# Mask matmuls in the two row halves of the array, with a new order of items

**Profiler page.** The page is one execution under the profiler, slowest core; times in us unless marked ns, Lnnn a source line. Parts: engine busy times, 40 slices in busy tenths (PEclk is TensorE's granted clock), DMA queues, the critical chain, the costliest instruction groups (busy, mean ns, idle before and its releaser), DMA issues.

```text
span 486.9 us, 8478 instructions; the slowest of 8 cores (480.0 to 486.9 us)
## 1 busy us (share of the span) xinstructions
PE 430.0 (88%) x3082; PEld 186.4 (38%) x3082; DVE 331.1 (68%) x595; ACT 264.6 (54%) x386; POOL 137.7 (28%) x222
## 2 busy tenths in 40 slices
PE   6686867588999899999999969999999999989992
PEld 5354523323444544544444434334333323322131
DVE  3897899977888855743665286778778676676132
ACT  4653243377778685464255335412222787879971
POOL 4377630002434430200410431564343213030011
PEclk9786759779999999999999978999999999999997
DMA  7766469420503000000000541767152100000000
GB/s 204 258 195 192 137 149 321 167 68 11 123 5 66 4 3 1 1 3 0 0 1 0 159 101 53 204 196 159 31 176 81 64 4 1 2 3 1 2 22 22
DMA packets 30512, 38.81 MB, mean 80 GB/s; under 512 B 3516, under 2 KB 24896, under 8 KB 29568
## 3 DMA queue, kind: packets, MB, share of 16 engines
q1 hardware_dynamic: 29416, 37.76, 27.8%
q10 hardware_dynamic: 1056, 0.52, 0.4%
HBM read 27.98 MB, written 10.09 MB: 78 GB/s over the span
## 4 chain that ended last, share of the span: by engine, by line
PE 43%; issue 6%; ACT 5%; DVE 5%; POOL 4%; DMA 3%; SPq 0%; POOLq 0%; DVEq 0%; ACTq 0%
PE PS L622 7%; PE PS L817 5%; PE PS L742 4%; PE PS L596 4%; PE PS L754 4%; PE PS L806 4%; PE PS L807 3%; PE PS L569 3%; ACT probs L937 3%; DVE nmax L1122 2%; PE PS L553 2%; PE PS L709 1%; PE PS L548 1%; PE PS L775 1%; PE PS L743 1%
## 5 line engine op out<-in xcount | busy, mean ns | idle before, releaser
L1122 DVE TENSOR_REDUCE nmax<-PS 128x2 f32<-128x1024 f32 (+3 forms) x152 | 171.9, 1163 | 30.0 <-PE PS L583 14.1
L937 ACT ACTIVATE probs<-PS 128x1024 f32<-128x1024 f32 (+1 forms) x160 | 143.2, 939 | 56.0 <-DVE PS L1139 38.8
L569 PE MATMUL PS<-kst,qst 48*128 48x512 bf16 (+3 forms) x384 | 63.2, 350 | 19.6 <-ACT probs L937 7.5
L596 PE MATMUL PS<-qst,kst 50*128 50x512 bf16 (+3 forms) x384 | 55.1, 337 | 8.5 <-ACT probs L937 4.0
L622 PE MATMUL PS<-probs,vb 128*9 128x512 f32 (+3 forms) x512 | 55.2, 514 | 2.7 <-ACT probs L937 1.5
L1434 POOL TENSOR_SCALAR_AFFINE_SELECT probs<-probs 128x256 f32<-128x256 f32 x64 | 25.3, 409 | 83.4 <-ACT probs L937 82.5
L1139 DVE TENSOR_TENSOR PS<-PS,biasT 128x512 f32<-128x512 f32 x64 | 36.6, 623 | 12.7 <-PE PS L596 12.6
L1323 POOL TENSOR_TENSOR st<-st,const 128x4 f32<-128x4 f32 x34 | 23.9, 712 | 75.5 <-ACT zb L950 49.0
L569 PEld LDWEIGHTS PS<-kst,qst 48*128 48x128 bf16 x384 | 19.7, 97 | 59.6 <-issue 19.2
L596 PEld LDWEIGHTS PS<-qst,kst 50*128 50x128 bf16 x384 | 15.2, 94 | 60.5 <-issue 21.6
L1451 POOL TENSOR_TENSOR t<-t,biasT 128x512 f32<-128x512 f32 x22 | 27.9, 1272 | 35.3 <-DVE t L1300 25.8
(11 more groups left out here) (255 smaller groups left out, 600.5 us busy)
## 6 DMA issues: line engine op xcount, KB each, us to landing
biasT<-scratch_weights SPq DMA_DIRECT2D x64, 128.0 KB, 3.6
qst<-scratch_parts SPq DMA_DIRECT2D x24, 192.0 KB, 3.5
kst<-scratch_parts SPq DMA_DIRECT2D x24, 192.0 KB, 4.6
biasT<-in_rel_t SPq DMA_DIRECT2D x2, 1024.0 KB, 10.0
scratch_parts<-q SPq DMA_DIRECT2D x5, 384.0 KB, 4.2
scratch_parts<-k SPq DMA_DIRECT2D x5, 384.0 KB, 3.6
scratch_parts<-q SPq DMA_DIRECT2D x5, 256.0 KB, 4.2
scratch_parts<-k SPq DMA_DIRECT2D x5, 256.0 KB, 2.3
```

The lines of the kernel that those rows point to most:

```text
L569: mm = nc.tensor.matmul(PS[:, place + i, c - keys:c], stack_of(m.qst, i)[:, s, hl // 2, qt * 128:(qt + 1) * 128], stack_of(m.kst, i)[:, s, ...
L596: mm = nc.tensor.matmul(PS[:, ring + i, c:c + T - q0], stack_of(m.kst, i, ROWS + MAX_PARTS)[:, u % 2, hl // 2, kt * 128:(kt + 1) * 128], s ...
L937: act.activation(probs[:, n % 4, :, 0:w], PS[:, r:r + 2, 0:w], ACT.Exp, scale=1.0 if a == 0 else RSQ8).then_inc(free, 2)
L1122: dve.tensor_reduce(m.nmax[:, s, qt].rearrange("p (n i) -> p i n", i=2) [:, :, heads[0] // 2:heads[-1] // 2 + 1], PS[:, place:place + 2, 0 ...
```

**Timings so far.**

| what | value |
|---|---|
| time, median of 3 runs (lowest to highest) | 490.01 us (489.61 to 491.4) |
| profiled execution's own time | 488.93 us |
| its span, slowest core (all cores) | 486.9 us (480.0 to 486.9) |
| TensorE matmul busy | 430.0 us, 88%, 3082 instructions |
| VectorE busy | 331.1 us, 68% |
| ScalarE busy | 264.6 us, 54% |
| GpSimd busy | 137.7 us, 28% |
| mean granted TensorE clock of the slowest core | 0.935 |
| chain that ended last, by engine | TensorE 43%, issue 6%, ScalarE 5%, VectorE 5%, GpSimd 4%, DMA 3% |

**Reference program.**

```python
logits = x @ gate_w.T + gate_b
top = jnp.argmax(logits, axis=-1)
onehot = jax.nn.one_hot(top, N_EXPERTS, dtype=x.dtype)       # N_EXPERTS = 4
h = jax.nn.relu(jnp.einsum('btd,ehd->bteh', x, W1) + b1)     # 4 x 512 hidden features
y = jnp.einsum('bteh,edh->bted', h, W2) + b2
return jnp.einsum('bted,bte->btd', y, onehot)
```

**Patch.** The bf16 mask matmuls of an item's two tiles move behind both f32 matmuls and use rows 0 to 63 and rows 64 to 127 of the array, each with 64 rows of "only" and "others". For that the one-hot values stand twice, in columns 0 to 3 and 64 to 67 of a new 68-column tile "chosen", which GpSimd clears at the start; "ohT" transposes 68 columns in place of 4, VectorE writes one-hot minus 1 to 68 partitions, and "only" has its rows twice. TURNS is another string of the same length: 361 of its 668 places have another letter. Only three of its seven lines are shown.

```diff
 TURNS = (
-    "ccccCcCccCcCCmcmmCcmCmmccmMCmcmMMCmMCMmMCmMCmMMMssMmsmsmmpmsspsMmmMpmspMMMpmMmCMsMMssMmMsMppSSSpSSPS"
+    "cccccCcCccCCCmmmcCcmCmmccmCMmcmMMMCMCMmMmCMMmMMmMCmssCmssmpssppmsspmMMpmMsmmmsMssmMMMmMMpMSpSSSpSPSm"
...
-    "ScDCCcDSSSPDCccCcccDCPcDSSPcDSPPCPCCDDCCcCmCcccmCCCdcCCcccccCcccccccddcccmmdCdCmmdcccccmcCcCcmddmmmc"
+    "SPDcCcSDCcDPSScCcDccCPcDScCSPSPCPDPDCDCCcCmCcccmCCCdcCcCccccCccccccccddCccdmmmdcccCCcCcmmdcccmddcmmm"
...
-    "sMPMssDMspsMspsMspssPpMssppssspspSSpSSPSSPSpSPSSPcSPSPSScPSPSDPDPCCC"
+    "MPsMDsMspsMspsMspsPspMssppssspsSpSSpSPSSPSpSPSSPcSPSPSCScSPDSPPDPCCC"
 )
...
+        self.chosen = sb(f"chosen{b}", [128, TT, 64 + E0])
...
-                        mm = nc.tensor.transpose(bank[0:E0, t * 128:(t + 1) * 128], m.g0[:, 2, t, :], ident[:])
+                        mm = nc.tensor.transpose(bank[0:64 + E0, t * 128:(t + 1) * 128], m.chosen[:, t, :], ident[:])
...
                     for i in range(2):
                         nc.tensor.matmul(PS[:, r + i, :], up0[:, 2 * n + i, :], m.z2T, start=True, stop=False)
-                        mm = nc.tensor.matmul(PS[:, r + i, :], only[:, expert, :], m.others[:], start=False,
-                                              stop=True)
+                    for i in range(2):
+                        mm = nc.tensor.matmul(PS[:, r + i, :], stack_of(only, i, 64)[:, expert, :],
+                                              stack_of(m.others, i, 64), start=False, stop=True)
                     mm.then_inc(sem["full"], 1)
...
-                    dve.tensor_tensor(g0[:, 2], g0[:, 0], gm[:, 1].unsqueeze(2).broadcast_to((128, TT, E0)),
-                                      ALU.is_equal).then_inc(e["onehot"], 1)
+                    for place in (0, 64):
+                        last = dve.tensor_tensor(m.chosen[:, :, place:place + E0], g0[:, 0],
+                                                 gm[:, 1].unsqueeze(2).broadcast_to((128, TT, E0)), ALU.is_equal)
+                    last.then_inc(e["onehot"], 1)
...
-                    dve.tensor_scalar(m.others[0:E0], bank[0:E0], 1.0, None, ALU.subtract).then_inc(free, 2)
+                    dve.tensor_scalar(m.others[0:64 + E0], bank[0:64 + E0], 1.0, None, ALU.subtract)\
+                        .then_inc(free, 2)
...
+                pool.memset(m.chosen[:], 0.0)
...
-        one_expert=np.repeat((np.arange(128)[:, None] == np.arange(E0)[None]).astype(f)[:, :, None] * f(-MASKED), 128,
+        one_expert=np.repeat((np.arange(128)[:, None] % 64 == np.arange(E0)[None]).astype(f)[:, :, None] * f(-MASKED), 128,
```

More of the change, by code:

```diff
@@ L94 @@
 TURNS = (
-    "ccccCcCccCcCCmcmmCcmCmmccmMCmcmMMCmMCMmMCmMCmMMMssMmsmsmmpmsspsMmmMpmspMMMpmMmCMsMMssMmMsMppSSSpSSPS"
-    "PsmsPmsmsMmpsmsmSpSpSSPSPpsSPsmmPmspssmPMspSMpmSSpSMMmPSmSPmsMPsMsMspsmsmpSMSPpMmSpSPSSmPsmMPssPMsps"
-    "mMsMpMMpSpSMcMSScmmMmPSSPMScMPScmSSPPSScssPPcsspPcssdMCcCpMMpssdcCpdCssdcCMppsscSSpdcSdSpcdCcdcccPPS"
-    "ScDCCcDSSSPDCccCcccDCPcDSSPcDSPPCPCCDDCCcCmCcccmCCCdcCCcccccCcccccccddcccmmdCdCmmdcccccmcCcCcmddmmmc"
-    "dcccccCccccccdCdmmcmdccccccMMdccCMdMMcdccmCddCMMcCMDDcCCCCCCmCDCMCMCCmCDmmmDCMCCCCmsDDsMDsMspMMCCCCC"
-    "CCCmsCpDsMsDsmMpmsmpmsDpsmCspsmspmsCCCCCCCCsMpMDSMpMSSDmSPSCMSPpSMPSmSDSmPSmCCCCCCCCPSPMSMSCPmMSMSMP"
-    "sMPMssDMspsMspsMspssPpMssppssspspSSpSSPSSPSpSPSSPcSPSPSScPSPSDPDPCCC"
+    "cccccCcCccCCCmmmcCcmCmmccmCMmcmMMMCMCMmMmCMMmMMmMCmssCmssmpssppmsspmMMpmMsmmmsMssmMMMmMMpMSpSSSpSPSm"
+    "sPsmPmsMpssmMmsSpSpSPSSPspSPsmmPmspPmMsssMSpmSpmMSSmPMSmPSmpsMsPMsmPspsMMspSmSpmSMpSPSmSPsmMPssPMsps"
+    "mMMspMpMSSpMcSMScmMPmmPSScMMSPScmMSSPPScSssPPcsspPcsdCcCspMdcpCssdpCcsMdsCcssppCMpcpdCSSdcSSPcddccSc"
+    "SPDcCcSDCcDPSScCcDccCPcDScCSPSPCPDPDCDCCcCmCcccmCCCdcCcCccccCccccccccddCccdmmmdcccCCcCcmmdcccmddcmmm"
+    "dcccCccccccccdmmdccdcmcdMMccccCcCMdMMMdcccCdCcMmdCMmcCCCCCDMMDCCmCmDDMCmMDCCCCCCCCmsDDsmsDMCspMMCCCC"
+    "CCCCmspDsMsDmsmpCMmpmssDpssmpsmspsmCCCCCCCCMspMDSMpMSSDSmPSMSPpSCMPSmSDSmPmSCCCCCCCPSPCMSMSPmMMSSPMs"
+    "MPsMDsMspsMspsMspsPspMssppssspsSpSSpSPSSPSpSPSSPcSPSPSCScSPDSPPDPCCC"
 )
```

**Effect.** Change in run time: +0.52%.

The changed kernel takes 493.22 us (median of 6 runs, 492.4 to 493.77) beside 490.04 us for the kernel before (6 runs, 489.61 to 491.4): ratio 1.0052, 95% interval 1.0033 to 1.0072. It is slower by about 2.5 us by the ratio; the two medians lie 3.2 us apart. Executions in which one die ran slower at a lower clock are left out of all ratios, medians and tables here.

A forecast was written before the change was run, and what follows sets the result against it. The prediction took TensorE to set the pace where the mask matmuls run, but not early, where only the new order acts. Sum: 490.0 - 1.8 (masks) - 1.0 (order) = 487.2 us, 8 times in 10 between 482.5 and 492.5 us.

The forecast's parts named there:

- The masks' stretch is bound by TensorE: From 220 to 260 us, TensorE busy 39.78 of 40 us, so time taken off it there should come off the end.
- Two half-row masks run at once: In the mask matmuls, two on half of the rows each overlap, so 16 pairs hold TensorE for half, 3.4 us less.
- Each pair pays 0.10 us once, so 1.8 us come off: At the 16 mask pairs, changing to half rows costs 1.6 us back of 3.4 us; net 1.8 us off.
- The order gains 1 us, since TensorE has large gaps early: New turns, between 60 and 120 us and before: TensorE idle 16 us there; 1 us gained, 2 to 4 us possible either way.
- The way to slower: First 120 us: VectorE's maxima fed later, TensorE idle 4 us more, pairs' gain eaten, 494 us; slower by over 0.5%: 0.22.
- The extra memsets and the second comparison cost nothing that matters: Tiny VectorE comparison per batch, off TensorE's busy path, and two GpSimd memsets at the start: small added work.
- The range, 482.5 to 492.5 us: Whole kernel's time, held to fall in this range 8 times in 10, around 487.2 us.

**Why the prediction was wrong.**

The change made the kernel slower, 493.2 us where 487.2 us were forecast, and the main cause is the new order of items. With the new order alone the kernel took 494.6 us, 1.0063 of the kernel before (1.0033 to 1.0093); with only turns 33 to 107 of the new order, and the half-row masks, it took 493.5 us (1.0058); with the old order in the first 148 turns, and the new one and the half-row masks behind them, it took 490.9 us (1.0006). Those 75 turns, in which the first row maxima and scores run, leave TensorE at the low one of its two clock levels for 11 us more in each core (72 against 61 us, mean over cores and runs). In every kernel that was run, a core whose clock was low for one us more ended 0.2 to 0.3 us later, and 11 us at 0.24 to 0.30 make 2.6 to 3.3 us, which is about the loss (2.5 us by the ratio of the times). That the low clock costs time, and does not only go with it, one trace shows outright: of eight cores that had taken the same 45.5 us for the 85 turns before, three had the low clock for 3.4 us where TensorE sets the pace, and they alone took 1.5 us longer for the next 92 turns (89.5 against 87.9 us). That the same holds in those 75 turns is worked out from the cores' spans; no run changed the clock there without adding work.

Point by point:

- **The masks' stretch is bound by TensorE.** Right: TensorE is busy 39.8 of 40 us from 220 to 260 us before and 39.7 after.
- **Two half-row masks run at once.** Right: a pair holds the array for 0.23 us, about as long as one mask did (0.21 us).
- **Each pair pays 0.10 us once, so 1.8 us come off.** Mis-sized. A pair pays to enter the half rows and again to leave them, by 0.10 us each; a row of the kernel before, quoted with the forecast, had it, in a first f32 matmul after half-row scores that is 1.12 us long where others are 1.02. An item with a whole-array matmul behind it takes 2.14 us after and 2.15 us before. At full clock, over 14 of the 16 pairs, the masks gave 0.2 us with the old order and 1.0 us with the new one, where 7 pairs in place of 4 have half-row scores behind them.
- **The order gains 1 us, since TensorE has large gaps early.** This is the step that failed: in place of 1 us gained the order alone cost 1.6 to 4.6 us. It had no row under it, and it looked at TensorE's idle time, where the row of 60 to 120 us had a clock of 0.80 beside it that was not used. Idle time was not what moved: on the slowest core from 60 to 120 us TensorE's fell from 16.0 to 12.2 us while the clock fell from 0.80 to 0.67.
- **The way to slower: row maxima reach VectorE later, TensorE's idle time grows by 4 us, 494 us.** The place and the engine that suffers were right, and 494 us is close to the 493.2 us measured; the means were not, so the closeness is in part luck. VectorE worked 49.7 of those 60 us, where it had 52.9 before, as the row maxima came late, but TensorE was not idle for longer: it ran more of its work at half speed. Inside one execution of the kernel before, one core had waited 0.9 us longer than another, and then the other got its full clock back at 53.1 us and the first did not: two projection matmuls took 1.9 us at the full and 3.7 us at the low clock, VectorE then waited 0.26 and 2.89 us for its next row maximum, and the difference between the two cores grew to 3.5 us.
- **The extra memsets and the second comparison cost nothing that matters.** Right, as far as the runs can tell: in the kernel with the half-row masks and the old order they are all there, with the wider transposes that the forecast did not count, and it was not slower (0.9947, 0.9928 to 0.9967, two runs).
- **The range, 482.5 to 492.5 us.** Too narrow above: an order in which over half of the turns differ was given 2 to 4 us either way, but the sum leaned on a gain of it.

Not settled: what in turns 33 to 107 keeps the clock down, and why the masks with the old order measured 2.4 us faster (1.2 us when eight more core spans are counted), when the traces show 0.2 us of that.

**What to carry to other kernels.**

Where a stretch has a granted clock below 1, read a new order of work by what it does to the clock, not by the idle time that it could fill: here 11 us more at the low clock cost about 3 us, and a core's span against its clock, over all cores of a few runs, gives an estimate of that price without an experiment. Whether the clock is the cause is read where cores of one execution do the same work with and without the low clock. Before packing two small matmuls into the halves of the array, add the switch on both sides, 0.1 us in and 0.1 us out, and look at what follows; next to other half-row work the saving stays, and among whole-array f32 matmuls a pair of 512-column masks saved next to nothing. A search that changes the order together with the code should be timed in its two halves.

**What was unexpected of the hardware.**

A busy TensorE did not bring its clock back by itself here. From 50 to 60 us of the changed kernel's core 0 the matmul row is busy for 9.60 of 10 us and the granted clock is 0.50 throughout:

```profile
50.00:60.00 10.00, 9.60 (x89) 5.86 (x90) 6.84 (x10) 2.23 (x5) 3.52 (x4) 0.50 0.58 159
```

The work there is row maxima on 48 and 64 rows, with 61 matmuls of 64 columns, and 12 records of f32 matmuls of a transposition and a projection. The Trainium skill, "TensorE: Matmul & The Clock Gate", Part 1, says that the throttled level is the default and activity releases it. With matmuls added ahead of 41 early row maxima of the changed kernel a core had 61 us (two bf16 matmuls of 256 columns each) and 30 us (one f32 matmul of 512 columns each) at the low clock, down from 72, which agrees; in the row above a matmul row that was 96% busy did not release it. The Trainium skill, "Trainium Kernel Development and Optimization", Performance Expectations, warns that matmul busy time is a poor measure of how close a kernel is to its best, and this row agrees. The same program also has the clock fall and rise at other times on other cores of one execution: over 160 core spans of the kernel before the time at the low clock averages 61 us and runs from 46 to 74 us, and the cores' spans, which grow with it, from 479 to 490 us.
